# First head group and all values handed over inside SBUF, modulation as rows, and 124 padding tokens in the local layers

**Profile.** How to read it: one execution, slowest core, us unless ns; L and a number is a source line. 1 busy time by engine, 2 the same in 40 slices (tenths; PEclk the granted TensorE clock), 3 DMA queues, 4 the chain that set the end, 5 groups by cost and what they waited for, 6 DMA issues and landing times. The chain is left out here.

```text
span 944.1 us, 12225 instructions; the slowest of 8 cores (937.8 to 944.1 us)
## 1 busy us (share of the span) xinstructions
PE 758.0 (80%) x4248; PEld 470.5 (50%) x4248; DVE 459.9 (49%) x1147; ACT 389.3 (41%) x839; POOL 99.9 (11%) x115
## 2 busy tenths in 40 slices
PE   5719798998875899879977484789985988998597
PEld 2418233333324787665645132546654755665365
DVE  3717787773133455644075534256661214666222
ACT  2500264566353334321232242566663416766331
POOL 0014000000000000000000000333220012432000
PEclk9955699999987999778999887899998988999799
DMA  8485590000040000001000080500000000000000
GB/s 242 137 188 77 71 209 26 2 1 3 0 135 1 1 1 1 1 2 44 1 1 1 15 252 0 190 1 2 1 1 1 0 1 1 1 1 1 1 1 28
DMA packets 29516, 38.78 MB, mean 41 GB/s; under 512 B 4952, under 2 KB 19928, under 8 KB 29328
## 3 DMA queue, kind: packets, MB, share of 16 engines
q1 hardware_dynamic: 29456, 38.01, 16.0%
HBM read 31.98 MB, written 5.92 MB: 40 GB/s over the span
## 5 line engine op out<-in xcount | busy, mean ns | idle before, releaser
L740 ACT ACTIVATE ca_pt<-ca_p_s 128x512 f32<-128x512 f32 (+3 forms) x192 | 79.6, 498 | 93.2 <-PE ca_p_s L650 79.1
L621 PE MATMUL ca_p<-ca_ks,ca_qs 96*128 96x512 bf16 (+3 forms) x152 | 53.4, 370 | 36.0 <-PEq L94 24.6
L758 DVE CUSTOM_DVE_ANT_0 ca_kept<-ca_p,g_mqk 128x256 f32<-128x256 f32 (+3 forms) x98 | 45.4, 489 | 34.9 <-POOL ca_mp L592 22.2
L647 PE MATMUL ca_p_s<-ca_qs,ca_ks 99*128 99x512 bf16 (+3 forms) x192 | 52.2, 341 | 2.3 <-DMA ca_qs<-ca_mt 2.1
L621 PEld LDWEIGHTS ca_p<-ca_ks,ca_qs 96*128 96x128 bf16 x152 | 15.6, 108 | 73.9 <-issue 29.3
L1523 ACT ACTIVATE lo_pr<-lo_p_s,lo_nm 128x256 f32<-128x256 f32 x80 | 37.0, 474 | 35.5 <-DVE lo_nm L1591 35.5
L659 PE MATMUL ca_p_o<-ca_pt,ca_vg 128*32 128x512 f32 (+3 forms) x384 | 41.6, 506 | 1.2 <-DVE ca_osb L785 0.7
L761 DVE TENSOR_REDUCE ca_mp<-ca_p 128x1 f32<-128x512 f32 x54 | 35.5, 682 | 10.8 <-PE ca_p L621 10.3
L1591 DVE TENSOR_REDUCE lo_nm<-lo_p_s 128x2 f32<-128x512 f32 x40 | 25.8, 686 | 29.3 <-PE lo_p_s L1406 29.3
L2147 DVE SCALAR_TENSOR_TENSOR ml_hh<-ml_p_a,g_ml_vec,ml_ge 128x320 f32<-128x320 f32 x24 | 13.2, 551 | 50.9 <-ACT ml_ge L2114 50.9
L1362 PE MATMUL lo_p_q<-lo_gx,g_lo_wq 128*128 128x128 f32 x176 | 26.5, 314 | 13.7 <-POOL lo_gx L1338 13.7
(11 more groups left out here) (333 smaller groups left out, 1690.5 us busy)
## 6 DMA issues: line engine op xcount, KB each, us to landing
part_dram<-sp_part SPq DMA_DIRECT2D x12, 256.0 KB, 5.4
g_ml_w<-in_mlp_w_dram SPq DMA_DIRECT2D x2, 1536.0 KB, 15.4
ca_qs<-part_dram SPq DMA_DIRECT2D x18, 128.0 KB, 6.3
ca_ks<-part_dram SPq DMA_DIRECT2D x18, 128.0 KB, 9.3
v_dram<-sp_v SPq DMA_DIRECT2D x2, 1024.0 KB, 7.0
g_wmod<-in_wmod_dram SPq DMA_DIRECT2D x1, 1536.0 KB, 10.0
ca_vg<-v_dram SPq DMA_DIRECT2D x3, 512.0 KB, 11.8
g_tab<-in_tab_dram SPq DMA_DIRECT2D x1, 1536.0 KB, 12.9
```

Of the source, the lines that this page charges most:

```text
L621: pe.matmul(bank[:, 0:c1 - c0], qs[r][0:R0, j, t * P:(t + 1) * P], ks[r][0:R0, j, c0:c1], start=True, stop=True).then_inc(s_s1, 1)
L647: ins = pe.matmul(p_s[j][:, c0:512], ks[u][0:R0 + 3, j, kt * P:(kt + 1) * P], qs[u][0:R0 + 3, j, n * 512 + c0:(n + 1) * 512], start=True, ...
L740: act.activation(pt[:, st % 2, j, c0:512], p_s[j][:, c0:512], ACT.Exp).then_inc(s_ex, 1)
L758: ins = dve.tensor_tensor_reduce(kept[:, n % 2, 0:c1 - c0], bank[:, 0:c1 - c0], mqk[:, 512 - (c1 - c0):512], 1.0, -3.0e38, ALU.add, ALU.ma ...
```

**Starting point.**

| what | us |
|---|---|
| median of 3 runs | 946.99 |
| the profiled execution's own time | 945.88 |
| its span, slowest core | 944.1 |
| span of the cores | 937.8 to 944.1 |
| PE busy | 758.0 (80%) |
| DVE busy | 459.9 (49%) |
| ACT busy | 389.3 (41%) |
| DMA, mean over the span | 41 GB/s |

**Task.**

```python
# layer 0, x is (4, 1024, 256)
mod = silu(c) @ wmod                                  # six vectors of 256 per layer: sa, ca, ga, sb, cb, gb
h = layernorm(x) * (1 + ca) + sa
q, k, v = h @ Wq.T + bq, h @ Wk.T + bk, h @ Wv.T + bv # 16 heads of 16
x = x + ga * ((softmax(causal(q @ k.T / 4)) @ v) @ Wo.T + bo)
...                                                   # light local attention, routed heavy attention, layer-1 mixing
# layer-1 ffn: DEPTH = 2 local layers
for l in range(2):
    h = shift_token(x)                                # half of the channels from the token before
    q, k, v = rotary(l2norm(h @ wqkv ...))            # 8 heads of 64
    x = x + local_attention(q, k, v) @ wo             # windows of 128 queries, keys of this window and the one before
    h = layernorm(shift_token(x)) * g + b
    a, b = split(h @ w1 + b1)
    x = x + (a * gelu(b)) @ w2 + b2
```

**Change tried.** Four things are changed. (1) The parts of the first head group go straight from the split stage's part tile to `qs[0]` and `ks[0]` by transfers inside SBUF (the weight columns of q and k are ordered on the host so that a group's rows lie in 64 partitions, element by head); the parts are still saved to DRAM for the other three groups. (2) The values are written by DVE into the four groups' value tiles, and the DRAM copy of them is gone. (3) Modulation outputs are computed in five rows of 512 columns with c stationary (padded to 32 columns) and the weights moving, then turned by eight transposes. (4) The even core's own range begins 124 tokens before token 0, so its 640 tokens are 124 of padding and 516 real ones; on every core, layer 1's first window has 4 queries and one key block, and layer 1's MLP works in two blocks of 258 tokens instead of 320. Layer 0's sizes stay. The output has 516 columns.

```diff
-OWN_START = (0, T - OWN)
-OWN_OUT = 576
-NBL = OWN // 2
+FEW = 4
+PAD = WIN - FEW
+LAST = OWN - PAD
+OWN_START = (-PAD, T - OWN)
+OWN_OUT = 515
...
                 def save(i, p, h, sem):
                     tok = slice(i * NB, (i + 1) * NB)
                     sp.wait_ge(sem, 2 * i + h + 1)
-                    sp.dma_start(g["part_dram"][p, :, half[h], tok], part[i][:, p, half[h], :]).then_inc(s_out, 16)
+                    for c, q in enumerate((QP, KP)[h]):
+                        if q == p:
+                            sp.dma_start((g["qs"], g["ks"])[h][0][A_HD * c:A_HD * (c + 1), :, tok], part[i][0:64, p, 2 * h, :])\
+                              .then_inc((g["s_first"], g["s_second"])[i], 16)
+                    sp.dma_start(g["part_dram"][p, :, half[h], tok], part[i][:, p, half[h], :]).then_inc(g["s_saved"][i], 16)
...
-                sp.wait_ge(s_out, SAVES * NBLK)
-                load_group(sp, g, 0, NBLK - 1, NBLK, g["s_second"])
-                sp.wait_ge(s_late, 16 * (len(g["late_loads"]) + 1))
+                sp.wait_ge(g["s_saved"][0], SAVES)
+                sp.wait_ge(g["s_first"], GROUP_LOADS)
...
-                    for q in range(2):
-                        ins = dve.tensor_tensor(v[i][:, 2 * n + q, :, 0:A_HD], ...
+                    for r in range(A_G):
+                        ins = dve.tensor_tensor(vg[r][:, t:t + 2, :, 0:A_HD], ...
...
+                def mod_row(b, bank):
+                    w, at, c = (g["wmod0"], 512 + 512 * b, 0) if b < 2 else (g["wmod1"], 512 * (b - 2), DK)
+                    row = slice(32 * (b % 4), 32 * (b % 4) + 32)
+                    for k in range(DK):
+                        ins = pe.matmul(bank[row, :], g["cz"][:, c + k, :], w[:, k, at:at + 512], start=(k == 0), stop=(k == DK - 1),
+                                        tile_position=(0, row.start))
+                    ins.then_inc(s_mod, 1)
...
                 for x in range(AHEAD):
                     first_pass(*divmod(x, NU))
-                    if 4 <= x < 44 and x % 2 == 0:
-                        mod_part((x - 4) // 2)
+                    if x == 7:
+                        pe.wait_ge(g["s_late"], 16 * (len(g["late_loads"]) + 1))
+                        for b in range(5):
+                            mod_row(b, (p_m, p_o)[b // 4])
+                    if x == 27:
+                        mod_turn()
...
+        def few(i):
+            return skip == 0 and i == 0
+        def nq(i):
+            return FEW if few(i) else WIN
+        def nk(i):
+            return 1 if few(i) else KW // P
...
-            mlp_stage(nc, g, d, f"ml{layer}")
+            mlp_stage(nc, g, d, f"ml{layer}", (0, PAD)[layer], (OWN, LAST)[layer] // 2)
```

More of the change, by code:

```diff
@@ L320, in split_stage @@
         f, r1, r2 = (s.sb(n, [P, 4, NB]) for n in ("f", "r1", "r2"))
-        part = [s.sb(f"part{i}", [P, 3, 4, NB], BF16) for i in two]
-        v = [s.sb(f"v{i}", [P, NTB, A_H, 32]) for i in two]
+        part, vg, cz = [s.sb("part0", [P, 3, 4, NB], BF16), g["part1"]], g["vg"], g["cz"]
         p_x = [s.ps(f"p_x{k}") for k in range(4)]
@@ L326, in split_stage @@
         pm = p_x[3]
[L327 to L330, removed]
+        names = "c load zero exp cs mm mod x mean xc sq var l rs v hn px fe c1 r1 c2 r2 c3 ini pv ve".split()
+        (s_cl, s_load, s_zero, s_exp, s_c, s_mm, s_mod, s_x, s_mean, s_xc, s_sq, s_var, s_l, s_rs, s_v, s_hn, s_px, s_fe,
+         s_c1, s_r1, s_c2, s_r2, s_c3, s_ini, s_pv, s_ve) = (s.sem(x) for x in names)
         half = [slice(0, 2), slice(2, 4)]
@@ L371, in _ @@
                 pool.memset(g["bias"][:, 1:2], 0.5 * LN_SHIFT * LN2).then_inc(s_zero, 1)
-                for i in two:
-                    pool.memset(v[i][:, :, :, A_HD:A_HD + 1], 1.0).then_inc(s_ini, 1)
-                    pool.memset(v[i][:, :, :, A_HD + 1:32], 0.0).then_inc(s_ini, 1)
+                for r in range(A_G):
+                    pool.memset(vg[r][:, :, :, A_HD:A_HD + 1], 1.0).then_inc(s_ini, 1)
+                    pool.memset(vg[r][:, :, :, A_HD + 1:32], 0.0).then_inc(s_ini, 1)
+                pool.memset(cz[:, :, :], 0.0).then_inc(s_ini, 1)
+                pool.wait_ge(s_ini, 2 * A_G + 1)
             @block.tensor
@@ L550, in causal_stage @@
         osb = s.sb("osb", [P, 2, 512])
-        kept = s.sb("kept", [P, 2, 512])
+        mrow, kept = (g["Y"][:, k, 0:1024].rearrange("p (a b) -> p a b", a=2) for k in range(DK))
         rq, rqe = s.sb("rq", [P, 4, 4]), s.sb("rqe", [P, 4, 4, 32])
@@ L558, in causal_stage @@
         p_o, p_m = s.ps("p_o"), s.ps("p_m")
[L564 removed]
+        names = "ini lda ldb ldc s1 mxa mxb dv mt me md st ex pv oe dn rd re db on ahead mm t x gate ones mod mc mr mrt".split()
         (s_ini, s_lda, s_ldb, s_ldc, s_s1, s_mxa, s_mxb, s_dv, s_mt, s_me, s_md, s_st, s_ex, s_pv, s_oe, s_dn, s_rd,
          s_re, s_db, s_on,
[L567 removed]
+         s_ahead, s_mm, s_t, s_x, s_gate, s_ones, s_mod, s_mc, s_mr, s_mrt) = (s.sem(x) for x in names)
         s_ld = (s_lda, s_ldb, s_ldc)
@@ L622, in first_pass, with mod_turn @@
                               start=True, stop=True).then_inc(s_s1, 1)
[L624 to L631, removed]
+                def mod_row(b, bank):
[5 more added lines that the diff above has]
+                    ins.then_inc(s_mod, 1)
+                def mod_turn():
+                    pe.wait_ge(s_mr, 2)
+                    for q in range(4):
+                        pe.transpose(p_m[:, q * P:(q + 1) * P], mrow[:, 0, q * P:(q + 1) * P], g["ident"][:, :])
+                    for q in range(4):
+                        ins = pe.transpose(p_o[:, q * 32:(q + 1) * 32], mrow[0:32, 1, q * P:(q + 1) * P], g["ident"][0:32, 0:32])
+                    ins.then_inc(s_mrt, 1)
                 def turn_maxima(r):
-                    pe.wait_ge(s_mc, 2)
                     pe.wait_ge(s_on, 2 * max(0, r - 1) + (r > 0))
@@ L732, in _ @@
                 act.preload_act_table_set("exp_and_others")
+                act.wait_ge(s_mod, 4)
+                act.activation(mrow[:, 0, :], p_m[:, :], ACT.Copy).then_inc(s_mr, 1)
+                act.wait_ge(s_mod, 5)
+                act.activation(mrow[0:32, 1, :], p_o[0:32, :], ACT.Copy).then_inc(s_mr, 1)
                 for r in range(NR):
@@ L808, in _ @@
                     maximum(*divmod(x, NU))
+                    if x == 43:
+                        dve.wait_ge(s_mrt, 1)
+                        turned = p_m[:, :].rearrange("p (q j z) -> p j q z", q=4, j=4)
+                        for part, own in ((M0[:, 4:12], turned[:, 0:2, :, 0]), (M1[:, 0:8], turned[:, 2:4, :, 0])):
+                            dve.tensor_copy(part.rearrange("p (j q) -> p j q", q=4), own).then_inc(s_mc, 1)
+                        dve.tensor_copy(M1[:, 8:12], p_o[:, 0:P].rearrange("p (q z) -> p q z", z=32)[:, :, 0]).then_inc(s_mc, 1)
                     if x == NU - 1:
-                        dve.wait_ge(s_mod, 1)
-                        dve.tensor_copy(M0[:, 4:12], p_m[:, 4:12]).then_inc(s_mc, 1)
-                        dve.tensor_copy(M1[:, :], p_m[:, 12:24]).then_inc(s_mc, 1)
                         split_maxima(0)
@@ L1397, in scores @@
                         pe.wait_ge(s_ke, i + 1)
-                    mk = mask[:, 3 if slot(i) else 2 if off(i) else 1 - skip, :]
+                    kw, last = nk(i) * P, slice(WIN - nq(i), WIN)
+                    mk = mask[:, 0 if off(i) == 0 else 1 if off(i) == WIN else 2 + slot(i), 0:kw]
                     for e in range(2):
                         pe.wait_ge(s_ex, upto(a, NE, ((r - 1) * 2 + e + 1) * MH if r else 0))
-                        pe.matmul(p_s[e][:, :], idb[:, :], mk.rearrange("p (o n) -> p o n", o=1).to_broadcast([P, MH, KW]), start=True, stop=False)
+                        pe.matmul(grid(p_s[e], i), idb[:, last], mk.rearrange("p (o n) -> p o n", o=1).to_broadcast([P, MH, kw]),
+                                  start=True, stop=False)
                     for mi in range(MH):
@@ L1405, in scores @@
                             own = slice(64 * e, 64 * e + 64)
-                            ins = pe.matmul(p_s[e][:, mi * KW:(mi + 1) * KW], qt[own, m, :], kt[own, m, :, :], start=False,
+                            ins = pe.matmul(p_s[e][0:nq(i), mi * KW:mi * KW + kw], qt[own, m, last], kt[own, m, 0:nk(i), :], start=False,
                                             stop=(mi == MH - 1), tile_position=(64 * e, 0))
@@ L1415, in transposes @@
                     pe.wait_ge(s_te[1 - e], upto(a, RN, (j + 1) // 2))
-                    flat = pr[:, r, e, :, :].rearrange("p m n -> p (m n)")
-                    for x in range(4):
-                        ins = pe.transpose(p_t[:, x * P:(x + 1) * P], flat[:, x * P:(x + 1) * P], g["ident"][:, :])
+                    for mi in range(MH):
+                        for x in range(nk(i)):
+                            at = (mi * (KW // P) + x) * P
```

(44 more changed lines are left out.)

129 lines of the change are left out of this document (67 added, 62 removed).

**Forecast.** It took the first pass, PE-full at half clock before, to become DVE-bound without the products. Gains of 13 (hand-over with first pass) + 9.5 + 4.5 = 27 us, less 1 us extra work, gave 921 us, range 911 to 932 us.

**Effect.** Run time went down by 2.6%.

The changed kernel takes 923.0 us (median of 4 runs, 922.63 to 923.37); the kernel before, on the same chip, 948.02 us. The ratio is 0.9744, with a 95% interval of 0.971 to 0.9778. The kernel before varies more (four runs, 943.6 to 949.48), so the difference of the medians, 25 us, is the upper end: the two profiled executions differ by 22.5 us (945.88 and 923.37), and the median span of their cores by 22 us (942.15 and 920.1). In the experiments some cores ran at a lower granted clock and took longer, so each of them is read from the cores with a mean granted clock of 0.885 or more.

What follows compares the result with a forecast made beforehand.

Steps and rivals of the forecast that it cites:

- The hand-over: Split to causal stage: with the group moved inside SBUF, the first pass starts near 49.5 us, 17 us earlier.
- only two or three issues of about 0.45 us and a barrier remain: Hand-over: all that is left after the last part is made at 46.65 us, in place of DRAM stores and loads.
- worst case: Whole kernel: 36 SBUF issues hold up the queue, rows starve DVE at half clock, weight loads eat late gain: about 953 us.
- The first pass: Causal stage: modulation products vanish, worth some 6 us, but the block of rows makes it a net cost of about 3 us.
- the price of the five rows: First pass: 20 instructions of 512 columns, 8.5 us at full clock, 17 at half; taken as 12, DVE's queue covering 3.
- The other half of the forecast: First pass: without the modulation's products on PE, the rest becomes DVE-bound, worth some 6 us.
- Layer 1's MLP: Second local layer: 160 matmul instructions at 258 columns for 320, 8.3 us at full clock, 9.5 us gained in all.
- Layer 1's first window: Second local layer: transposes and values, 4.7 us per attention, nearly vanish; weight loads and next window's preparation stay; gain 4.5 us.
- Extra work: Finer split of the values' additions costs DVE about 1 us in the split stage; the sum loses 1 us for small extra work.

**Why the prediction was right.**

**The main cause.** The kernel became faster by 22 to 25 us for two main reasons. First, the first head group no longer goes through DRAM between split and causal stage: the gap before the first pass fell from 20.2 to 5.65 us (median of the cores), 14.55 us, and with the parts of q and k alone sent through DRAM again the gap was back at 15.3 us. That shows 9.65 us for the parts; the other 4.9 us go with the values, by difference and by the wait from the last store's issue to its landing, which was 8.0 us with the values in the queue and 3.1 us without. Second, layer 1's MLP works on 516 columns in place of 640: 54.6 to 45.5 us, 9.1 us, and with 640 columns put back it took 54.7 to 54.8 us. Modulation as rows gains about 3 us in the causal stage (188.7 and 189.1 us on two cores with the columns put back, 185.9 us with rows), and the small first window of layer 1, meant to save, cost 2.3 us.

The forecast was 921 us and the measured time is 923.0 us, but that closeness is in part luck: the sum is better than its terms, because two misses cancel:

- **The hand-over, forecast 17 us.** The mechanism was right and the size too large: it gave 14.55 us. The step that failed is "only two or three issues of about 0.45 us and a barrier remain". The moves and stores of the second block, 18 in all, went through one queue at about 0.6 us each and were behind the data: the last issue ended 4.3 us after the last part was made. The forecast had the many issues only in its worst case. With the second block's six stores issued after the barrier, the gap was 2.46 and 1.84 us on two cores.
- **The first pass, forecast as a loss of 3 us.** This is where the forecast had the wrong sign. The step that failed is the price of the five rows: it took 12 us for them, by 20 instructions one after another at 0.83 ns a column. They took 6.0 us on the slowest core and 4.6 to 6.0 us on the eight, although the granted clock was at half (0.50) for most of that time. Their weight loads show why: groups of four begin at 55.87, 56.73 and 57.58 us, 0.85 us apart, which is the time of one instruction of 512 columns at half clock (512 x 1.67 ns, twice the 0.83 ns). Four rows ran at once, each in its own 32 columns of the array; only the fifth, alone, ran in series. The Trainium skill, TensorEngine Tiling (Array Packing), Key Properties, states that different tiles can load weights and multiply in parallel; this trace agrees, with 16 instructions in 3.66 us. The other half of the forecast was right, that the pass without the modulation's products goes at VectorE's pace and gains some 6 us by it: VectorE was busy for 9.98 of 10 us where it had 8.11, and the 6 us came out, since the pass on the slowest core is 1.5 us shorter with 4.84 us of VectorE's waiting for the rows in it. So the first group's pass got 1.5 to 2.9 us shorter (30.8 to between 27.9 and 29.3), and the whole causal stage 3.3 us (189.2 to 185.9). With the products put back as columns the pass took 30.85 us, as before, and the median span was 2.4 us longer.
- **Layer 1's MLP, forecast 9.5 us.** Right: 9.1 us, with the busy time of its three main groups of matmuls at 0.82 for 0.81 of the columns.
- **Layer 1's first window, forecast as a gain of 4.5 us.** Wrong in sign: the stage went from 114.0 to 116.3 us. The step that failed is to count a window's price in busy time at one clock. Transposes and values did shrink, from 4.7 to 1.9 us. But behind the small window TensorE had only 1.8 us of idle time and then weight loads with 4 moving columns, and the granted clock stayed at half for about 10 us in place of 3: 16 instructions of the output projection took 3.57 us for 1.95. The forecast's worst case had the late gain lost to weight loads; here the loss came with the half clock. With ten matmuls of 512 columns filling the idle time, eight of them extra, the clock stayed at full and the stage took 112.6 us. With the window full again it took 113.05 us. These two runs differ by 0.4 us only, and the first still carries the filler; what the small window would be worth at full clock without it isn't shown.
- **Extra work, forecast 1 us in the split stage and 1 us elsewhere.** The split stage stayed the same (+0.1 us in the median, though +1.9 us on the slowest core). The route and light stage is 1 us longer in the median, with the same code in it. Its length goes with its mean granted clock: 136.7 to 137.6 us at 0.881 to 0.887, 138.2 us at 0.858 and 141.5 us at 0.830 on the cores of the changed kernel, and 137.1 to 137.2 us at 0.867 on seven of the eight cores before. What sets where the clock falls in it stays open, so this isn't put down to the extra work.

By the two wrong signs the forecast stood 6.8 us too high in gain for the window (4.5 forecast, a loss of 2.3 measured) and 6.3 us too low for the first pass (a loss of 3 forecast, 3.3 gained). These two cancel almost wholly.

**What to carry to other kernels.**

When a round trip through DRAM is replaced by moves inside SBUF, count the issues: here each cost the queue about 0.6 us, and issuing what only later consumers need behind the barrier took another 3.5 us off the gap. When one window or tile is made small, ask what it does to TensorE's clock for the full ones behind it; here ten bf16 matmuls of 512 columns (2.3 us) in front of them saved 3.7 us. Before pricing matmuls with few output rows in series, look at their tile positions: four in different column groups took the time of one.

**What the runs showed of the hardware.**

- Behind the small window TensorE was busy for 2.00 of every 2 us from 791 to 801 us and its granted clock stayed at 0.50 (1.2 GHz) from 793 to 801 us, while it did projections of 4 and of 128 moving columns with a float32 weight load for each. Before the change it was likewise busy for 10.00 of 10 us at 0.50 in the first pass, among single-column products (45 instructions in 10 us).
- The 16 instructions of the output projection with 4 moving columns took 3.57 us at half clock and 1.95 us at full clock; the 16 of the next queries' projection with 128 moving columns 3.76 and 2.03 us.
- Four float32 matmuls with 32 stationary and 512 moving columns, at four column positions, took 0.85 us together at half clock.
- SyncE's queue took 0.55 to 0.59 us to issue a move inside SBUF or a store of the second block's parts. Six DRAM loads of 128 KB took 3.68 us to issue in the changed kernel and 2.65 us before (0.61 and 0.44 us each), with another order of the rows in DRAM; that this order is the cause isn't shown.
